# First mixture of experts: gathers into twelve places of the array of normalised rows, twelve issued ahead in place of seven into four

## The chip, the cores and the metric

The kernel runs on one core of one Trainium2 chip. The metric is the device time of one execution in microseconds; the number compared is the median of several executions. Lower is better.

## What is computed

A small model in one launch: 8 samples of 64 image patches and 128 text tokens, 192 channels, so 1536 token rows. Patch and token embedding, a recurrent layer of 3-vectors, a mixture of 8 experts (2 per token), linear attention, a second mixture of 8 experts. The change lies in the first mixture:

```python
for e in range(NUM_EXPERTS):          # EMB = 192, HID = 288
    h = jax.nn.gelu(flat_x @ w1[e] + b1[e], approximate=False)
    y = h @ w2[e] + b2[e]
    out = out + y * gates[:, e:e + 1]  # gates is 0 but for the token's 2 experts
```

`flat_x` are the rows after a layer norm.

## The kernel before

**Rows to experts.** All of the model lies on one core: 1536 rows are 12 blocks of 128 partitions (`NJ = 12`). A token goes to two experts, so there are 3072 pairs of token and expert. The kernel sorts them by expert into tiles of 128 rows that have one expert each: `NT = 31` tiles, some rows of them padding. The normalised rows stand in the on-chip array `xn` (12 places of 192 channels on 128 partitions). SyncE writes them to the DRAM table `xn_rows` (`xd[0]` in the code). GpSimd then issues an indirect DMA per tile (`gather`, line 729), which fetches the tile's 128 rows from that table by the indices `idxs` into one of `RING = 4` places of `xs`, a part of the buffer `reg3` (in the trace `reg<-xn_rows,idxs`).

**Work on a tile.** In the first expert stage (`experts(0, ...)`) TensorE does for each tile: two transposes of the gathered rows (`t_x`, line 1905), which wait for the gather; the product with the expert's first weights (`g1`, four matmuls of line 1928); three transposes of the activated rows (`t_h`, line 1951); the product with the second weights (`g2`, six matmuls of line 1969). It runs them skewed: loop step i holds `t_x(i+3)`, `t_h(i)`, `g1(i+2)` and `g2(i-1)`. ScalarE applies the activation, VectorE copies what leaves PSUM: transposed rows (line 1525), transposed activations (line 1550) and the result (line 1559), the last into one of `YRING = 8` places of `ys`, in `a1`. GpSimd then issues the tile's expert write (`scatter`, line 737), an indirect DMA from `ys` to the DRAM table `expert_rows`.

**The order on GpSimd.** Its instructions are written out by hand and run in that order: seven gathers ahead (`ahead = RING + 3`), then 31 steps that hold the gather of tile i + 7, while there is one, and the expert write of tile i. From the fifth on, a gather waits until the transposes of the tile four earlier have read its place (`tx_mm`). An expert write waits until VectorE has copied the result (`y_ev`).

**What follows.** When all 31 writes have landed, SyncE and ScalarE load the written rows back in token order into `xn` and `a1` (`load_acc`), and VectorE adds them to the residual (line 1617). The weights of the second mixture are loaded behind that load on SyncE's queue. The second mixture has the same structure with other numbers; its gathers are `l = 1` in the code below and keep four places.

Of the kernel before, what the change touches and what calls it, by code (L numbers as in the profile page):

```python
# [32 lines left out]
P = 128  # L33
B, NPATCH, NTXT, D = 8, 64, 128, 192
T = NPATCH + NTXT
NTOK = B * T
NJ = NTOK // P
NPJ = B * NPATCH // P
KC = 96
# [8 lines left out]
NT = NTOK * TOPK // P + NE - 1  # L48
# [11 lines left out]
PAIRS = sum(PBLK)  # L60
PAIR0 = T - 2 * PAIRS
RING = 4
NWARM = 12
YRING = 8
NV = 2
# [29 lines left out]
def build(nc, x, out):  # L95
    ctx = ExitStack()
    with ctx:
# [3 lines left out]
        def sem(name):  # L101
            return ctx.enter_context(nc.semaphore(name))
# [15 lines left out]
        D2 = DX + TOPK  # L118
        xd = [nc.dram_tensor(f"xn_rows{l}", [ROWS, w], F32, kind="Internal").ap() for l, w in enumerate((D, D2))]
# [256 lines left out]
        inv_mm = sem("inv_mm")  # L376
        route_done = sem("route_done"); idx2_ready = sem("idx2_ready"); land_ready = sem("land_ready"); turn_come = sem("turn_come")
        xs_ready = [sem(f"xs_ready{s}") for s in range(RING)]
        scat = [sem(f"scat{s}") for s in range(YRING)]
        tx_mm = sem("tx_mm"); tx_ev = sem("tx_ev"); g1_mm = sem("g1_mm"); act_done = sem("act_done")  # L380
        w1r_act = sem("w1r_act"); w2r_act = sem("w2r_act"); w1r_dve = sem("w1r_dve")
# [148 lines left out]
        def turns(l, i, ring):  # L530


            return l * sum(1 for n in range(NT) if n % ring == i % ring) + i // ring
# [89 lines left out]
        def _(pool):  # L623
# [98 lines left out]
            def expert_dma(l):  # L722

                def gather(i):

                    if i >= RING:

                        pool.wait_ge(tx_ev if l else tx_mm, l * NT + i - RING + 1)
                    pool.indirect_dma_start(xs[:, i % RING, 0:(D, D2)[l]], None, xd[l],  # L729
                                            bass.IndirectOffsetOnAxis(ap=idxs[:, i:i + 1], axis=0)  # L730
                                            ).then_inc(xs_ready[i % RING], 16)

                def scatter(i):

                    pool.wait_ge(y_ev, l * NT + i + 1)
                    if l == 0:
                        pool.indirect_dma_start(ybuf, bass.IndirectOffsetOnAxis(ap=idx2[:, i:i + 1], axis=0),  # L737
                                                ys[:, i % YRING, :], None).then_inc(scat[i % YRING], 16)
                        return
                    if i == 1:  # L740
                        pool.wait_ge(scat[0], 16 * (turns(l, 0, YRING) + 1))
                    if i >= 2:


                        landed = pool.value_load(land[0:1, i:i + 1], min_val=LAND[0], max_val=LAND[1])
                        pool.wait_ge(scat[(i - 1) % YRING], landed)
                        pool.sem_inc(turn_come, 1)
                        pool.wait_ge(scat[(i - 2) % YRING], 16 * (turns(l, i - 2, YRING) + 1))
                    pool.indirect_dma_start(out, bass.IndirectOffsetOnAxis(ap=idxs[:, i:i + 1], axis=0),  # L749
                                            ys[:, i % YRING, :], None, compute_op=ALU.add).then_inc(scat[i % YRING], 16)  # L750

                pool.wait_ge(xd_written, 16 * (3, 6)[l])
                pool.wait_ge(zero_done, 16 * 4)
                pool.wait_ge(route_done, l + 1)
                ahead = RING + (3, 2)[l]
                for i in range(ahead):
                    gather(i)
                if l:
                    pool.wait_ge(stored, 16)
                    pool.wait_ge(land_ready, 1)  # L760
                else:
                    pool.wait_ge(idx2_ready, 1)
                for i in range(NT):
                    if i + ahead < NT:
                        gather(i + ahead)
                    scatter(i)
# [1016 lines left out]
        def _(pe):  # L1783
# [106 lines left out]
            def experts(l, hid, hc, w1, w2, biased):  # L1890
# [7 lines left out]

                def t_x(i):

                    s = i % RING
                    pe.wait_ge(xs_ready[s], 16 * (turns(l, i, RING) + 1))
                    if l == 0:
                        for k in range(NK):
                            ins = nc.tensor.transpose(bank[s % 2][0:KC, k * P:(k + 1) * P],  # L1905
                                                      xs[:, s, k * KC:(k + 1) * KC], ident)
                    else:


                        if i >= 2:  # L1910
                            pe.wait_ge(tx_ev, NT + (i if i > 2 else 1))
                        dst = two_banks[X_BANKS[i == 1]]
                        for k in range(NK3):
                            for a in range(2):
                                rs = slice(64 * a, 64 * a + 64)
                                ins = nc.tensor.transpose(
                                    dst[:, a, 64 * k:64 * k + 64],
                                    xs[rs, s, 64 * k:64 * k + P],
                                    con[rs, C_ID + 64 * a:C_ID + 64 * a + 64])
                    ins.then_inc(tx_mm, 1)  # L1920
# [548 lines left out]
```

## Time and profile before

| | us |
|---|---|
| median of 3 executions | 447.68 |
| range of the 3 | 447.43 to 450.7 |
| the profiled execution | 448.95 |
| its span, first to last instruction | 447.1 |

The profiled execution has 1.85 us around its span and lies 1.27 us above the median. The times of rows in the trace are microseconds from the start of the span. The trace has gathers and expert writes on GpSimd at the time in which the engine prepares the transfer; the transfer itself ends later.

### The profile page before, as it was taken

The page shows a single profiled execution, that of the slowest core. Times are in us where ns is not written, and L with a number is a line of the kernel's source. Part 1 is how long each engine was busy: PE and PEld are TensorE (multiplying, and loading weights), DVE is VectorE, ACT ScalarE, POOL GpSimd, SP SyncE. Part 2 cuts the span into 40 slices and gives each one's busy share as a digit, 9 for nine tenths or more (in the row PEclk, how much of TensorE's full clock was granted, in tenths as well). Part 3 has the DMA queues.
Part 4 walks back from the last instruction along what each step waited for, and adds up shares of the span by engine and source line. Part 5 has one row for each costly group of instructions (what it writes and reads, how often), then busy time and mean ns, then how long its engine had stood idle before and what let it go on. Part 6 is the DMA issues. An engine that isn't in the chain of part 4 may idle for free.

```text
span 447.1 us, 10299 instructions
## 1 busy us (share of the span) xinstructions
PE 409.8 (92%) x3599; PEld 326.6 (73%) x3608; DVE 291.1 (65%) x1358; ACT 197.3 (44%) x374; POOL 225.9 (51%) x266
## 2 busy tenths in 40 slices
PE   9999998989788999999879889868999999999991
PEld 5653755637436989898647669536999999999991
DVE  6689999999882444544386258995656556556541
ACT  1487845441651111111045104655656656656650
POOL 5303797797045677776500001426465665765442
PEclk9999699999986999999999999999999999999998
DMA  8519200010222122222299991192323333333322
GB/s 238 99 32 258 62 1 2 1 36 1 84 80 72 60 73 81 81 71 72 81 272 232 237 241 42 49 200 75 57 44 57 60 54 65 53 55 60 44 20 27
DMA packets 39226, 38.33 MB, mean 86 GB/s; under 512 B 7568, under 2 KB 36356, under 8 KB 39176
## 3 DMA queue, kind: packets, MB, share of 16 engines
q1 hardware_dynamic: 27958, 22.35, 21.7%
q0 software_dynamic: 9312, 14.03, 15.3%
q10 hardware_dynamic: 1906, 1.30, 1.0%
q8 instruction: 30, 0.49, 0.5%
q14 instruction: 20, 0.16, 0.1%
HBM read 27.29 MB, written 10.37 MB: 84 GB/s over the span
## 4 chain that ended last, share of the span: by engine, by line
PE 62%; DMA 14%; DVE 11%; issue 4%; ACT 4%; POOL 4%; POOLq 1%; DVEq 0%; ACTq 0%
DMA out<-a,idxs 11%; PE bank L1942 8%; PE bank L1976 7%; PE bank L1928 7%; PE bank L1969 6%; PE bank L2022 4%; POOL reg L698 3%; PE bank L1790 2%; PE bank L1951 2%; ACT xn L825 2%; PE bank L2217 2%; PE bank L1905 2%; PE bank L2252 1%; PE bank L1805 1%; DMA reg<-xn_rows,idxs 1%
## 5 line engine op out<-in xcount | busy, mean ns | idle before, releaser
L729 POOL DMA_INDIRECT reg<-xn_rows,idxs x62 | 60.6, 977 | 29.9 <-issue 14.6
L749 POOL DMA_INDIRECT out<-a,idxs x31 | 50.2, 1619 | 49.5 <-DMA out<-a,idxs 39.2
L1942 PE MATMUL bank<-reg,xT 64*128 64x128 f32 x1116 | 69.2, 275 | 0.2 <-DVE reg L1535 0.2
L1976 PE MATMUL bank<-reg 64*128 64x192 f32 x744 | 65.9, 323 | 1.1 <-DVE a L1562 1.1
L1942 PEld LDWEIGHTS bank<-reg,xT 64*128 64x128 f32 x1116 | 65.2, 188 | 0.4 <-DVE reg L1535 0.4
L1976 PEld LDWEIGHTS bank<-reg 64*128 64x128 f32 x744 | 60.0, 187 | 1.3 <-issue 1.3
L1036 ACT ACTIVATE reg<-reg 128x1152 f32 x31 | 36.1, 1163 | 33.8 <-PE bank L1976 33.8
L1790 PE MATMUL bank<-con 128*128 128x512 bf16 x184 | 48.3, 419 | 1.2 <-issue 0.9
L1561 DVE TENSOR_SCALAR a<-bank,gs 128x192 f32<-128x192 f32 x31 | 13.0, 418 | 54.6 <-PE bank L1976 54.6
L1015 ACT ACTIVATE reg<-bank 128x288 f32<-128x288 f32 x31 | 12.7, 410 | 68.9 <-PE bank L1928 68.9
L737 POOL DMA_INDIRECT expert_rows<-a,idx x31 | 30.6, 987 | 15.6 <-DVE a L1559 8.0
L1790 PEld LDWEIGHTS bank<-con 128*128 128x128 bf16 x193 | 20.2, 108 | 25.0 <-issue 9.2
L1928 PE MATMUL bank<-reg,xTs 96*128 (+1 forms) x124 | 37.5, 427 | 0.0
L1559 DVE COPY a<-bank 128x192 f32<-128x192 f32 x31 | 11.1, 358 | 39.4 <-PE bank L1969 39.4
L1969 PE MATMUL bank<-reg 96*128 x186 | 35.2, 325 | 0.0
L1969 PEld LDWEIGHTS bank<-reg 96*128 96x128 f32 x186 | 31.7, 189 | 3.1
L1535 DVE TENSOR_SCALAR reg<-bank,gb 128x128 f32<-128x128 f32 x93 | 32.3, 402 | 0.0
L778 POOL TENSOR_SCALAR onep<-rs 128x3 f32<-128x3 f32 x4 | 0.9, 228 | 55.4 <-DVE nm L1180 55.4
L698 POOL TENSOR_TENSOR reg<-reg 128x128 f32<-128x128 f32 x63 | 26.1, 458 | 5.2 <-PE bank L2096 5.0
L1928 PEld LDWEIGHTS bank<-reg,xTs 96*128 96x128 f32 (+1 forms) x124 | 22.5, 203 | 3.8
L1300 DVE TENSOR_REDUCE bank<-reg 128x6 f32<-128x24 f32 x176 | 24.0, 182 | 0.0
L1293 DVE TENSOR_TENSOR reg<-reg,bank 128x18 f32<-128x18 f32 x176 | 22.8, 171 | 0.1
(361 smaller groups left out, 786.7 us busy)
## 6 DMA issues: line engine op xcount, KB each, us to landing
reg<-in_w2b SPq DMA_DIRECT2D x8, 576.0 KB, 9.9
reg<-in_w1b SPq DMA_DIRECT2D x8, 288.0 KB, 9.9
reg<-in_w1a SPq DMA_DIRECT2D x8, 216.0 KB
reg<-in_w2a SPq DMA_DIRECT2D x8, 216.0 KB
xn_rows<-xn SPq DMA_DIRECT2D x4, 384.0 KB, 2.8
reg<-in_w1b SPq DMA_DIRECT2D x8, 192.0 KB, 8.0
xn_rows<-xn SPq DMA_DIRECT2D x1, 1152.0 KB, 7.0
out<-h SPq DMA_DIRECT2D x1, 1152.0 KB, 9.6
```

The costliest lines, as they stand in the source:

```text
L698: ins = nc.gpsimd.tensor_tensor(term[b % 2][k][:, 0:n, :, r, :], second[:, :, :, r, k:k + 1].to_broadcast([P, n, NCH, 4]), first[:, :, :, ...
L729: pool.indirect_dma_start(xs[:, i % RING, 0:(D, D2)[l]], None, xd[l], bass.IndirectOffsetOnAxis(ap=idxs[:, i:i + 1], axis=0)).then_inc(xs_ ...
L737: pool.indirect_dma_start(ybuf, bass.IndirectOffsetOnAxis(ap=idx2[:, i:i + 1], axis=0), ys[:, i % YRING, :], None).then_inc(scat[i % YRING ...
L749: pool.indirect_dma_start(out, bass.IndirectOffsetOnAxis(ap=idxs[:, i:i + 1], axis=0), ys[:, i % YRING, :], None, compute_op=ALU.add).then ...
L1036: nc.scalar.activation(w2r[:, p, :], w2b.rearrange("p e c n -> p (e c n)")[:, bass.ds(e * W2R, W2R)], ACT.Copy).then_inc(w2r_act, 1)
L1300: V.tensor_reduce(slot(t)[:, ch, 0:3], entries[:, ch], AX, ALU.add).then_inc(scan_self[half], 1)
L1535: ins = V.tensor_scalar(dst[:, k], src[:, :, 64 * k:64 * k + 64], gb2[:, 0, k:k + 1], gb2[:, 1, k:k + 1], ALU.mult, ALU.add)
L1790: MM(bank[bk][:, :], con[:, 0:P // 2].bitcast(BF16), con[:, 0:2 * P].bitcast(BF16), start=True, stop=True)
L1928: ins = MM(bank[2 + p][:, 0:hid], xTs[0:r, p, k, :], w1v[0:r, bass.ds(e * (NK * hid) + k * hid, hid)], start=(k == 0), stop=(k == NK - 1))
L1942: ins = MM(bank[2 + 2 * p + a][:, c * P:(c + 1) * P], w1r[rs, p, col:col + hc], xT64[rs, p, k, :], start=(c == 0 and k == 0), stop=(c == n ...
L1969: ins = MM(bank[6 + p][:, 0:D], hTs[0:r, p, c * P:(c + 1) * P], w2v[0:r, bass.ds(e * (nhc * D) + c * D, D)], start=(c == 0), stop=(c == nh ...
L1976: ins = MM(bank[6 + a][:, 0:D], hT2[rs, p, c * P:(c + 1) * P], w2r[rs, p, c * D:(c + 1) * D], start=(c == 0), stop=(c == nhc - 1))
```

## The change

For the first mixture the gathers go to `xn` itself, whose rows have been written to DRAM by then: tile i into place i mod 12 (`RING0 = NJ`). Each of the twelve places has its own semaphore; eight are new, four are those of the embedding gathers at the kernel's start, with the count that these left (`XS0_BASE`). GpSimd issues twelve gathers before the first expert write, with no wait among them but the first one's; from the thirteenth on a gather waits for the transposes of the tile twelve earlier. The transposes read `xn`. The second mixture keeps its four places in `xs` and its six gathers ahead.

```diff
--- before.py
+++ after.py
@@ -60,6 +60,7 @@
 PAIRS = sum(PBLK)
 PAIR0 = T - 2 * PAIRS
 RING = 4
+RING0 = NJ
 NWARM = 12
 YRING = 8
 NV = 2
@@ -376,6 +377,8 @@
         inv_mm = sem("inv_mm")
         route_done = sem("route_done"); idx2_ready = sem("idx2_ready"); land_ready = sem("land_ready"); turn_come = sem("turn_come")
         xs_ready = [sem(f"xs_ready{s}") for s in range(RING)]
+        xs0_ready = [sem(f"xs0_ready{s}") for s in range(RING0 - 4)] + gath
+        XS0_BASE = [0] * (RING0 - 4) + [16 * B // 4] * 4
         scat = [sem(f"scat{s}") for s in range(YRING)]
         tx_mm = sem("tx_mm"); tx_ev = sem("tx_ev"); g1_mm = sem("g1_mm"); act_done = sem("act_done")
         w1r_act = sem("w1r_act"); w2r_act = sem("w2r_act"); w1r_dve = sem("w1r_dve")
@@ -723,10 +726,16 @@
 
                 def gather(i):
 
+                    if l == 0:
+                        if i >= RING0:
+                            pool.wait_ge(tx_mm, i - RING0 + 1)
+                        pool.indirect_dma_start(xn[:, i % RING0, :], None, xd[0],
+                                                bass.IndirectOffsetOnAxis(ap=idxs[:, i:i + 1], axis=0)
+                                                ).then_inc(xs0_ready[i % RING0], 16)
+                        return
                     if i >= RING:
-
-                        pool.wait_ge(tx_ev if l else tx_mm, l * NT + i - RING + 1)
-                    pool.indirect_dma_start(xs[:, i % RING, 0:(D, D2)[l]], None, xd[l],
+                        pool.wait_ge(tx_ev, NT + i - RING + 1)
+                    pool.indirect_dma_start(xs[:, i % RING, :], None, xd[1],
                                             bass.IndirectOffsetOnAxis(ap=idxs[:, i:i + 1], axis=0)
                                             ).then_inc(xs_ready[i % RING], 16)
 
@@ -752,7 +761,7 @@
                 pool.wait_ge(xd_written, 16 * (3, 6)[l])
                 pool.wait_ge(zero_done, 16 * 4)
                 pool.wait_ge(route_done, l + 1)
-                ahead = RING + (3, 2)[l]
+                ahead = (RING0, RING + 2)[l]
                 for i in range(ahead):
                     gather(i)
                 if l:
@@ -1898,14 +1907,14 @@
 
                 def t_x(i):
 
-                    s = i % RING
-                    pe.wait_ge(xs_ready[s], 16 * (turns(l, i, RING) + 1))
                     if l == 0:
+                        pe.wait_ge(xs0_ready[i % RING0], XS0_BASE[i % RING0] + 16 * (i // RING0 + 1))
                         for k in range(NK):
-                            ins = nc.tensor.transpose(bank[s % 2][0:KC, k * P:(k + 1) * P],
-                                                      xs[:, s, k * KC:(k + 1) * KC], ident)
+                            ins = nc.tensor.transpose(bank[i % 2][0:KC, k * P:(k + 1) * P],
+                                                      xn[:, i % RING0, k * KC:(k + 1) * KC], ident)
                     else:
-
+                        s = i % RING
+                        pe.wait_ge(xs_ready[s], 16 * (turns(0, i, RING) + 1))
 
                         if i >= 2:
                             pe.wait_ge(tx_ev, NT + (i if i > 2 else 1))
```

The order on GpSimd where the first expert stage begins, before: the gathers are line 729 (three behind the first without a wait, four with one), the expert write is line 737.

```order
L729 DMA reg3<-xn_rows0,idxs 128x192 [waits route_done,zero_done,xd_written]
L729 DMA reg3<-xn_rows0,idxs 128x192 x3
L729 DMA reg3<-xn_rows0,idxs 128x192 [waits tx_mm] x3
L729 DMA reg3<-xn_rows0,idxs 128x192 [waits tx_mm,idx2_ready]
L737 DMA expert_rows<-a1,idx2 7168x192 [waits y_ev]
L729 DMA reg3<-xn_rows0,idxs 128x192 [waits tx_mm]
```

The same place after the change: gathers are line 732, the expert write line 746.

```order
L732 DMA xn<-xn_rows0,idxs 128x192 [waits route_done,zero_done,xd_written]
L732 DMA xn<-xn_rows0,idxs 128x192 x11
L732 DMA xn<-xn_rows0,idxs 128x192 [waits tx_mm,idx2_ready]
L746 DMA expert_rows<-a1,idx2 7168x192 [waits y_ev]
L732 DMA xn<-xn_rows0,idxs 128x192 [waits tx_mm]
```

Twelve gathers now stand ahead of the row that waits for `tx_mm` and `idx2_ready`, and one gather more, the thirteenth, ahead of the first expert write; before, eight stood ahead of it.

The order on TensorE from the transposes of tile 3 (`t_x(3)`) to those of tile 4, before:

```order
L1905 MATMUL bank<-con,reg3 96x128 [waits xs_ready3]
L1905 MATMUL bank<-con,reg3 96x128
L1951 MATMUL bank<-con,reg3 96x128 [waits act_done]
L1951 MATMUL bank<-con,reg3 96x128 x2
L1928 ISA [waits tx_ev]
L1928 MATMUL bank<-reg2,xTs 128x288
L1928 ISA
L1928 MATMUL bank<-reg2,xTs 128x288
L1897 TENSOR_LOAD et
L1897 ISA x2
L1905 MATMUL bank<-con,reg3 96x128 [waits xs_ready0]
L1905 MATMUL bank<-con,reg3 96x128
```

After the change:

```order
L1913 MATMUL bank<-con,xn 96x128 [waits xs0_ready3]
L1913 MATMUL bank<-con,xn 96x128
L1960 MATMUL bank<-con,reg3 96x128 [waits act_done]
L1960 MATMUL bank<-con,reg3 96x128 x2
L1937 ISA [waits tx_ev]
L1937 MATMUL bank<-reg2,xTs 128x288
L1937 ISA
L1937 MATMUL bank<-reg2,xTs 128x288
L1906 TENSOR_LOAD et
L1906 ISA x2
L1913 MATMUL bank<-con,xn 96x128 [waits xs0_ready4]
L1913 MATMUL bank<-con,xn 96x128
```

The instructions and their order are the same; the transposes read `xn` in place of `reg3`, and tile 4 waits for a semaphore of its own place in place of that of tile 0's.

## Rows read from the trace of the kernel before

**Rows 1.** The page, part 1: busy time, share of the span, instructions.

```profile
PE 409.8 (92%) x3599; PEld 326.6 (73%) x3608; DVE 291.1 (65%) x1358; ACT 197.3 (44%) x374; POOL 225.9 (51%) x266
```

**Rows 2.** Busy time by stretch of the first expert stage (timeline windows), with TensorE's granted clock.

```profile
137.00:142.00 5.00, 5.00 (x16) 3.55 (x15) 0.89 (x3) 0.82 (x2) 3.21 (x4) 0.50 0.28 81
142.00:147.00 5.00, 5.00 (x29) 4.32 (x28) 2.48 (x7) 0.82 (x2) 0.97 (x2) 0.90 0.10 28
147.00:207.00 60.00, 60.00 (x362) 53.88 (x361) 27.60 (x74) 9.84 (x24) 45.98 (x47) 1.00 0.25 77
207.00:217.00 10.00, 10.00 (x62) 9.14 (x60) 4.64 (x12) 1.23 (x3) 5.06 (x7) 1.00 0.15 49
```

**Rows 3.** Timeline of TensorE: start, length, what ran, idle time before.

```profile
135.29 0.42 PE L1905 MATMUL bank<-con,reg 128*96 128x128 f32 x2 [1.52 <-DMA reg<-xn_rows,idxs]
136.56 0.67 PE L1905 MATMUL bank<-con,reg 128*96 128x128 f32 x2 [0.85 <-DMA reg<-xn_rows,idxs]
137.01 2.13 PE L1928 MATMUL bank<-reg,xTs 96*128 x4
...
143.63 0.38 PE L1905 MATMUL bank<-con,reg 128*96 128x128 f32 x2
...
153.63 0.38 PE L1905 MATMUL bank<-con,reg 128*96 128x128 f32 x2
...
208.67 0.39 PE L1905 MATMUL bank<-con,reg 128*96 128x128 f32 x2
```

**Rows 4.** Who waited for whom, 100 to 222 us: total, times, longest.

```profile
PE bank L1905 <- DMA reg<-xn_rows,idxs: 2.4, 2, 1.5
```

**Rows 5.** Timeline of GpSimd, start of the stage and its last gather.

```profile
132.58 1.04 POOL L729 DMA_INDIRECT reg<-xn_rows,idxs  x1 [3.90 <-DVEq L1497]
133.93 0.95 POOL L729 DMA_INDIRECT reg<-xn_rows,idxs  x1 [0.30 <-issue]
...
140.18 0.95 POOL L729 DMA_INDIRECT reg<-xn_rows,idxs  x1 [0.30 <-issue]
142.67 0.94 POOL L729 DMA_INDIRECT reg<-xn_rows,idxs  x1 [1.55 <-PE bank L1905]
146.97 1.01 POOL L737 DMA_INDIRECT expert_rows<-a,idx  x1 [3.35 <-DVE a L1559]
148.29 0.98 POOL L729 DMA_INDIRECT reg<-xn_rows,idxs  x1 [0.30 <-issue]
...
204.84 0.97 POOL L729 DMA_INDIRECT reg<-xn_rows,idxs  x1 [0.30 <-issue]
```

**Rows 6.** Timeline of GpSimd, last expert writes.

```profile
206.12 0.99 POOL L737 DMA_INDIRECT expert_rows<-a,idx  x1 [0.30 <-issue]
207.41 0.99 POOL L737 DMA_INDIRECT expert_rows<-a,idx  x1 [0.31 <-issue]
209.50 0.96 POOL L737 DMA_INDIRECT expert_rows<-a,idx  x1 [1.10 <-DVE a L1559]
...
216.90 0.97 POOL L737 DMA_INDIRECT expert_rows<-a,idx  x1 [0.34 <-DVE a L1559]
218.17 0.97 POOL L737 DMA_INDIRECT expert_rows<-a,idx  x1 [0.30 <-DMA expert_rows<-a,idx]
```

**Rows 7.** Timeline of VectorE: first, second and last copy of expert rows.

```profile
146.33 0.36 DVE L1559 COPY a<-bank 128x192 f32<-128x192 f32 x1 [1.40 <-PE bank L1969]
...
148.83 0.36 DVE L1559 COPY a<-bank 128x192 f32<-128x192 f32 x1 [1.35 <-PE bank L1969]
...
217.26 0.36 DVE L1559 COPY a<-bank 128x192 f32<-128x192 f32 x1 [0.64 <-PE bank L1969]
```

**Rows 8.** The line of the expert writes: time from issue to landing.

```profile
DMA to landing us min/median/max: 2.3/2.4/4.1
```

**Rows 9.** The chain that ended last, end of the stage.

```profile
218.17 2.36 DMA expert_rows<-a,idx
...
220.71 3.61 DMA a<-expert_rows
```

## The prediction

> **What bounds the kernel now.** I read the page first: TensorE is busy for 92% of the span, GpSimd for 51% [rows 1]. That is a mean over stages, and the change touches one of them, from the first gather at 132.58 us [rows 5] to the load of the written expert rows at 220.71 us [rows 9]. So I read the busy time by stretches of it [rows 2], then the timelines of the three engines that hand tiles to each other.
>
> The stretches say that TensorE has no gap from 137 us to 217 us: 5.00 of 5.00, 5.00 of 5.00, 60.00 of 60.00 and 10.00 of 10.00 us. From 147 us its granted clock is 1.00. Its pace is its own work: the transposes of tile 4 start at 143.63 and those of tile 30 at 208.67 [rows 3], 65.04 us for 26 tiles, 2.50 us a tile. The one place where TensorE waits for a gather is the start. The list of waits has 2.4 us in two waits [rows 4]; the timeline shows them ahead of tiles 0 and 1, 1.52 and 0.85 us [rows 3]. No wait for a gather is listed for the other 29 tiles.
>
> GpSimd comes next. Gather 8 starts at 148.29 and gather 30 at 204.84 [rows 5], 56.55 us for 22 steps of a gather and a write, 2.57 us a step, so 1.285 us an issue. It is slower than TensorE by 0.07 us a tile while it has gathers to issue. How near does that bring it to the edge? A gather takes 2.71 us (132.58 to 135.29, tile 0) or 2.63 us (133.93 to 136.56, tile 1) from its start to the transposes that waited for it [rows 3, 5]. With 2.71 us, gather 8 is there at 151.00 and is wanted at 153.63: 2.6 us to spare. Gather 30 is there at 207.55 and is wanted at 208.67: 1.1 us to spare. So the gathers run closer and closer, but they never arrive late in this execution.
>
> At the end of the stage GpSimd has caught up: write 25, at 209.50 us, had to wait 1.10 us for VectorE's copy [rows 6]. The last write goes out at 218.17, behind the last copy, which ended at 217.26 + 0.36 = 217.62 [rows 7], and behind write 29 at 216.90 [rows 6]. The chain goes on through its landing, 2.36 us, to the load at 220.71 [rows 9].
>
> **The change, part by part.** *Gathers 0 to 6.* They go out as before, one each 1.25 us (133.93 to 140.18 is 5 steps of 1.25 [rows 5]). Gathers 0 and 1, the two that TensorE waits for, have no wait for a place before and none after, and stand first in the queue both times. Saving: 0.
>
> *Gather 7.* It waited 1.55 us for the transposes of tile 3 [rows 5]. The wait goes. What is late next? Nothing: the tile is wanted by TensorE in loop step 4, at about 143.63 + 3 x 2.50 = 151.1 us, and gather 7 was there at 142.67 + 2.71 = 145.4. Saving: 0.
>
> *Gathers 8 to 12 ahead of the first write.* This is what the change adds on a queue. Gather 11 now starts at 133.93 + 10 x 1.25 = 146.43, gather 12 at about 147.7 (its wait, for the transposes of tile 0, was over at about 136), and write 0 at 147.7 + 1.28 = 149.0. Before it started at 146.97 [rows 5], so it is 2.0 us later. Its data were ready at 146.33 + 0.36 = 146.69 [rows 7].
>
> *The writes behind it.* They go on at 2.57 us a tile while the data come at 2.50, until gather 30 has gone out, which now stands ahead of write 18. Write 18 starts at 149.0 + 18 x 2.57 = 195.3; its data are ready at 146.69 + 18 x 2.50 = 191.7. So the writes are at most 3.6 us late. From there GpSimd has only writes, 1.29 us apart (206.12 to 207.41 [rows 6]): write 19 at 196.5, write 20 at 197.8, write 21 at 199.1, and the data of tile 21 are ready at 199.2. From write 21 on, nine tiles before the end, GpSimd waits for the data again, and the last writes stand where they stood. Cost at the end of the stage: 0.
>
> *Who could feel late writes in between?* Only VectorE, whose copy of tile i + 8 needs the place of tile i in `ys`. That copy comes 8 x 2.50 = 20.0 us behind the copy of tile i. A write is at most 3.6 us late, starts about 0.3 us behind its data and lands at most 4.1 us later [rows 8], together 8.0 us. 12 us are left; no wait. ScalarE and SyncE wait for all writes at the end, where nothing has moved.
>
> *The later gathers.* Gather 30 now goes out at 195.3 - 1.3 = 194.0 and is wanted at 208.67: the 1.1 us to spare become about 12. This is cover, and TensorE has no idle time there to give back. Saving in this execution: 0. The bound for other executions: if gathers are late by as much as they were early, 1.1 us, so much would come back.
>
> *The place itself.* The gathers write 128 rows of 192 channels as before and TensorE's transposes read the same shape; no row of before has them on `xn` in this stage. The nearest rows are the transposes of lines 1905 themselves, 0.38 us a pair [rows 3]. I take no difference, because shape, type and count of instructions are the same.
>
> *The five more gathers beside VectorE's copies.* A gather that starts without VectorE's copies beside it takes 0.95 us on GpSimd, one among them 0.97 to 0.98 [rows 5]. Five times 0.03 us is 0.15 us, all ahead of write 21 and so within the time that GpSimd catches up. 0.
>
> The sum is 0 for the stage and for the span: 447.1 us, with 1.85 us around it 448.95 for an execution like the profiled one. That one lies 1.27 us above the median. For a median I forecast **447.6 us**, between the two lower executions of before, 447.43 and 447.68, which agree within 0.25 us.
>
> **The rivals.** *Faster, at the start.* A reader who looks at the gathers' waits for a place would say: issue them earlier, and TensorE starts earlier and at full clock. Two things are to be had there: the 2.4 us of waits [rows 4], and the granted clock, which is 0.50 (1.2 of 2.4 GHz) from 137 to 142 us, behind those waits, where it is 1.00 from 147 us [rows 2]. At full clock these 5.0 us of work would take 2.5. Together 4.9 us, so 442.8 us. Against it speaks that the waits are those of tiles 0 and 1, whose gathers come no earlier; the first waits for VectorE's indices [rows 5]. I give it 2 in 100. The Trainium skill has this rule in DMA: Bandwidth & Descriptors (section Rules for kernel authors): issue the DMA early, compute, and wait for it late, so that the fixed cost is hidden. By it the time would be this rival's; the trace shows that the five gathers which now come earlier were already hidden.
>
> *Faster, at the tail.* In the executions without a profile the gathers could come a little later than here, and TensorE could wait for the last few. The 0.07 us a tile that GpSimd loses would have to be 0.12 for gather 30 to be 1.1 us later. If TensorE then waited as much again, 1.1 us would be saved: 446.6 us. For it: the three executions of before range over 3.3 us. Against it: the profiled one is not among the fastest and shows no such wait. 8 in 100; within 1% either way.
>
> *Slower, at the writes.* Twelve gathers now delay the first write, and the writes have to catch up before the last tile. The place is GpSimd's queue; the price is its time for an issue. All 62 issues start at 132.58, and the last must start by 218.17: 85.6 us, or 1.38 us an issue if GpSimd never waited. The rows give 1.25 to 1.29. Above 1.38 us the last write is late; at 1.45 us an issue it is 62 x 0.07 = 4.3 us late, so 452 us. For it: GpSimd's issues do get longer beside other work, from 0.95 to 0.99 [rows 5, 6]. Against it: these same issues, with the same neighbours, ran at 1.285 us through the whole stage. 4 in 100.
>
> *It does not do what it says.* If the gathers that share a semaphore with the embedding's gathers, or the thirteenth, waited for something else than meant, the stage would run as before, or TensorE would stop at tile 8. The order shows twelve gathers in a row and TensorE's instructions unchanged, so I give it 1 in 100, with no change of the time.
>
> **How the numbers follow.** About 1% of the time, 4.5 us, is what a measurement of this kernel can tell from no change. My forecast of no change has 85 in 100, the tail 8, the start 2, the late writes 4, the change without effect 1. Faster by over 1% is the start alone, 0.02; slower by over 1% is the late writes, 0.04; within 1% is the rest, 0.94. The range takes in the tail's 446.6 and the spread of executions: two of the three of before are 0.25 us apart, the profiled one 1.5 us above the lowest, the third more. I take 446.2 to 449.0.
>
> **What would show it right or wrong.** In the trace after the change TensorE waits for gathers ahead of tiles 0 and 1 alone, about 1.5 and 0.9 us, and has no other idle time to the end of the stage; its granted clock is 0.50 between 137 and 142 us as before. GpSimd has eleven gathers behind the first at 1.25 us, no wait of 1.55 us, and the first write at about 149.0. Writes wait for VectorE again from about write 21, at 199 us. The last write starts at about 218.2 and the load of the written rows at 220.7. The prediction is wrong if TensorE's waits for tiles 0 and 1 change, if its pace is not 2.50 us a tile, or if the writes have not caught up by tile 30.

## The result, and the profile after

The changed kernel takes 456.3 us (median of 10 executions, 452.12 to 458.29) against 450.57 us for the kernel before, measured beside it on the same chip (10 executions). The ratio is 1.0134 [1.0088, 1.018] (a 95% interval): slower by 1.3%. Ratios leave out slow executions, over 1.5% above the fastest of the same kernel, here one of the kernel before (455.61 us), so they are not quite those of the medians. No change was forecast, 447.6 us, and slower by over 1% had 4 in 100.

The profiled execution after takes 457.14 us, its span 454.6 us, 7.5 us more than before. The page shows that no engine has over 0.2 us more work; TensorE's busy time, which stands first, is even 0.7 us lower [rows 1]:

```profile
PE 409.1 (90%) x3599; PEld 326.0 (72%) x3608; DVE 291.0 (64%) x1358; ACT 197.5 (43%) x374; POOL 226.1 (50%) x266
```

So the 7.5 us are idle time, and the question is where. I begin with the stage that was changed. Busy time by stretch, with TensorE's granted clock third from the end, answers to [rows 2]:

```profile
134.00:138.00 4.00, 3.33 (x13) 1.16 (x11) 0.87 (x2) 0.00 (x0) 3.05 (x4) 0.88 0.20 53
138.00:142.00 4.00, 3.96 (x21) 3.07 (x22) 1.97 (x5) 0.82 (x2) 3.08 (x4) 1.00 0.27 74
142.00:147.00 5.00, 5.00 (x31) 4.41 (x30) 2.04 (x5) 1.23 (x3) 3.78 (x5) 1.00 0.27 79
147.00:207.00 60.00, 60.00 (x362) 53.92 (x361) 27.60 (x72) 9.86 (x24) 44.73 (x46) 1.00 0.25 77
```

TensorE again has no gap from 142 to 207 us. Its clock is 1.00 from 138 us on, where it was 0.50 from 137 to 142 us before. The timeline of TensorE, as in [rows 3]:

```profile
132.51 4.40 PE L1799 MATMUL bank<-con 128*128 128x512 bf16 x14
137.36 0.42 PE L1913 MATMUL bank<-con,xn 128*96 128x128 f32 x2 [0.45 <-DMA xn<-xn_rows,idxs]
138.04 0.42 PE L1913 MATMUL bank<-con,xn 128*96 128x128 f32 x2 [0.25 <-DMA xn<-xn_rows,idxs]
...
142.18 0.38 PE L1913 MATMUL bank<-con,xn 128*96 128x128 f32 x2
...
207.18 0.38 PE L1913 MATMUL bank<-con,xn 128*96 128x128 f32 x2
```

Tiles 0 and 1 are the only ones it waits for, and from tile 4 (142.18) to tile 30 (207.18) are 65.00 us, 2.50 us a tile as before. The list of waits, 100 to 222 us, says the same (answers to [rows 4]):

```profile
PE bank L1913 <- DMA xn<-xn_rows,idxs: 0.7, 2, 0.5
```

GpSimd's timeline, answering to [rows 5] and [rows 6]: the first gathers, the thirteenth, the first write, then gather 30 (195.51) and the writes behind it, of which write 24 (205.52) is the first that waits long for VectorE again.

```profile
134.03 1.04 POOL L732 DMA_INDIRECT xn<-xn_rows,idxs  x1 [3.90 <-DVEq L1506]
135.38 0.95 POOL L732 DMA_INDIRECT xn<-xn_rows,idxs  x1 [0.30 <-issue]
...
149.17 0.95 POOL L732 DMA_INDIRECT xn<-xn_rows,idxs  x1 [0.30 <-issue]
150.42 1.02 POOL L746 DMA_INDIRECT expert_rows<-a,idx  x1 [0.30 <-DVE a L1568]
...
195.51 0.97 POOL L732 DMA_INDIRECT xn<-xn_rows,idxs  x1 [0.30 <-issue]
196.78 0.99 POOL L746 DMA_INDIRECT expert_rows<-a,idx  x1 [0.30 <-issue]
...
203.20 0.97 POOL L746 DMA_INDIRECT expert_rows<-a,idx  x1 [0.30 <-issue]
205.52 0.97 POOL L746 DMA_INDIRECT expert_rows<-a,idx  x1 [1.34 <-DVE a L1568]
...
216.69 0.97 POOL L746 DMA_INDIRECT expert_rows<-a,idx  x1 [0.30 <-DMA expert_rows<-a,idx]
```

From the first gather to the last write are 216.69 - 134.03 = 82.66 us, against 218.17 - 132.58 = 85.59 us before [rows 5, 6]. The stage that was changed did not get longer. The span is 7.5 us longer in other places, which the starts of marked instructions divide up: +1.45 us ahead of the first gather, -2.93 in the stage, +4.06 from its last write to the first gather of the second mixture, +0.50 in that mixture, +4.42 behind the last output write.

The last of these is the one that came back whenever the loss did, as the runs below show. The last instruction of GpSimd is a DRAIN that stands at the end of each engine's program (line 97 before, 98 after; the kernel's code has no such call). SyncE has waited by then for the last output write to land and meets the other engines behind it. The lines of that place, kernel before (duration in ns, then the start):

```profile
L97 POOLq DRAIN  x1: 4886/4886/4886, 442.0 to 442.0; - x1
L97 SPq COMPARE_BRANCH  x1: 38/38/38, 445.9 to 445.9; - x1
```

and the changed kernel:

```profile
L98 POOLq DRAIN  x1: 9289/9289/9289, 445.1 to 445.1; - x1
L98 SPq COMPARE_BRANCH  x1: 38/38/38, 448.9 to 448.9; - x1
```

SyncE's branch comes when it has seen all output writes landed: 3.9 and 3.8 us after the drain began. Before, the drain ends 1.0 us later (442.0 + 4.89 = 446.9). After, it goes on to 454.4, 5.5 us behind the landing, when the output writes have all landed. SyncE's waits from 380 us on show what the program's end waits for; before:

```profile
SPq L97 <- PEq L97: 1.0, 1, 1.0
```

after:

```profile
SPq L98 <- PEq L98: 5.5, 1, 5.5
```

The releaser that these rows name is TensorE's sequencer, but its own drain ended at 441.5 us in the changed kernel; the one that is late is GpSimd.

### The profile page after: what moved, and what is told of

Same layout as the page of the kernel before. It is cut to its first block, busy times and chain, and to the rows that moved or that the text cites. A ratio compares the mean times of both kernels' runs of the same rounds, so it can differ in the third digit from the quotient of the medians.

```text
span 454.6 us, 10299 instructions
## 1 busy us (share of the span) xinstructions
PE 409.1 (90%) x3599; PEld 326.0 (72%) x3608; DVE 291.0 (64%) x1358; ACT 197.5 (43%) x374; POOL 226.1 (50%) x266
## 4 chain that ended last, share of the span: by engine, by line
PE 47%; DMA 28%; DVE 10%; issue 6%; ACT 4%; POOL 3%; POOLq 1%; ACTq 1%; SPq 0%; DVEq 0%
DMA out<-a,idxs 22%; PE bank L1937 7%; PE bank L1978 6%; PE bank L2031 4%; POOL reg L701 3%; PE bank L1799 3%; PE bank L1960 2%; PE bank L2226 2%; PE bank L1951 2%; DMA a<-expert_rows 2%; ACT xn L834 2%; PE bank L1913 1%; PE bank L1985 1%; PE bank L2233 1%; PE bank L2261 1%
## 5 line engine op out<-in xcount | busy, mean ns | idle before, releaser
L1799 PE MATMUL bank<-con 128*128 128x512 bf16 x184 | 49.6, 426 | 1.3 <-issue 1.1
L738 POOL DMA_INDIRECT reg<-xn_rows,idxs x31 | 30.6, 988 | 15.8 <-issue 8.2
L732 POOL DMA_INDIRECT xn<-xn_rows,idxs x31 | 29.9, 965 | 13.0 <-issue 7.3
L1937 PE MATMUL bank<-reg,xTs 96*128 (+1 forms) x124 | 35.3, 406 | 0.0
L1937 PEld LDWEIGHTS bank<-reg,xTs 96*128 96x128 f32 (+1 forms) x124 | 21.1, 190 | 3.5 <-issue 0.2
```

The lines of the kernel that those rows point to most:

```text
L732: pool.indirect_dma_start(xn[:, i % RING0, :], None, xd[0], bass.IndirectOffsetOnAxis(ap=idxs[:, i:i + 1], axis=0)).then_inc(xs0_ready[i % ...
L738: pool.indirect_dma_start(xs[:, i % RING, :], None, xd[1], bass.IndirectOffsetOnAxis(ap=idxs[:, i:i + 1], axis=0)).then_inc(xs_ready[i % R ...
L1799: MM(bank[bk][:, :], con[:, 0:P // 2].bitcast(BF16), con[:, 0:2 * P].bitcast(BF16), start=True, stop=True)
L1937: ins = MM(bank[2 + p][:, 0:hid], xTs[0:r, p, k, :], w1v[0:r, bass.ds(e * (NK * hid) + k * hid, hid)], start=(k == 0), stop=(k == NK - 1))
```

## The experiments

Seventeen kernels and the changed one again, each with one profile. The drain is read from the profile. Each ratio is to the kernel before, measured beside it on the same chip. The diffs show the lines that matter; the counts and waits that go with another semaphore are left out.

| run | what the gathers of the first / second mixture count on | drain, us | ratio |
|---|---|---|---|
| kernel before | ring's 4 / ring's 4 | 4.89 | |
| changed kernel | 8 new and 4 old / ring's 4 | 9.29 | 1.0134 [1.0088, 1.018] |
| e1_after_again | as the changed kernel | 9.29 | 1.0069 [1.003, 1.0107] |
| e2_ahead7 | as the changed kernel | 9.13 | 1.0104 [1.0065, 1.0143] |
| e3_four12 | ring's 4 / ring's 4 | 4.84 | 1.0022 [0.9985, 1.006] |
| e4_sems | ring's 4 / ring's 4 | 4.91 | 1.0011 [0.9975, 1.0048] |
| e5_place | ring's 4 / ring's 4 | 4.85 | 0.9968 [0.9934, 1.0002] |
| e6_semuse | 8 new and 4 old / ring's 4 | 9.13 | 1.0184 [1.0134, 1.0233] |
| e7_eight_old | ring's 4 and 4 old / ring's 4 | 8.80 | 1.014 [1.01, 1.0179] |
| e8_fewer | ring's 4 / ring's 4 | 5.22 | 0.9997 [0.9958, 1.0036] |
| e9_four_new | 4 new / ring's 4 | 8.06 | 1.0067 [1.0022, 1.0113] |
| e10_eight_first | ring's 4 and 4 new / ring's 4 | 8.72 | 1.0133 [1.0055, 1.0212] |
| e11_eight_both | ring's 4 and 4 new / the same 8 | 4.94 | 1.0023 [0.9986, 1.006] |
| e12_gath | 4 old / ring's 4 | 8.06 | 1.0043 [0.999, 1.0095] |
| e13_same_twelve | 8 new and 4 old / the same 12 | 5.70 | 1.0007 [0.9957, 1.0057] |
| e14_first_four | ring's 4, the first four gathers on 4 new / ring's 4 | 4.70 | 1.0009 [0.9959, 1.0059] |
| e15_last_four | ring's 4, the last four on 4 new / ring's 4 | 8.06 | 1.0107 [1.0056, 1.0159] |
| e16_writes | ring's 4 / ring's 4; the first mixture's writes on 8 new as well | 8.80 | 1.0139 [1.0081, 1.0197] |
| e17_g12_15 | ring's 4, gathers 12 to 15 on 4 new / ring's 4 | 8.13 | 1.0054 [1.0014, 1.0095] |
| e18_g20_23 | ring's 4, gathers 20 to 23 on 4 new / ring's 4 | 9.04 | 1.0089 [1.0041, 1.0137] |

"Old" are the four semaphores of the embedding gathers at the kernel's start. The drains fall into two groups, 4.70 to 5.70 us and 8.06 to 9.29 us, with nothing between. All ratios of the first group lie between 0.997 and 1.002, all of the second between 1.004 and 1.018.

Up to the drain the groups do not separate: it starts at 441.8 to 445.8 us in the twelve profiles with a long drain and at 442.0 to 444.6 in the eight with a short one. Against the kernel before, the long drains add 3.2 to 4.4 us, 0.7 to 1.0% of the time. In e6_semuse and e7_eight_old the whole loss is larger than their 0.9% (the intervals begin at 1.3 and 1.0%); what the rest of it is, no run shows.

### Order, places, numbers of semaphores

The first four runs ask which part of the change it is: the order on GpSimd, the places with their semaphores, or only that eight more semaphores exist and shift the numbers of those declared after them.

**e1_after_again**: the changed kernel, unaltered.

> The changed kernel once more, unaltered. If what made it slower belongs to the program, it is again about 1.3% (6 us) slower than the kernel before, and its profile again has a long drain of GpSimd at the end (9.3 us against 4.9 before) and a late last load of expert rows. If those were chance of one execution, the ratio is within 0.5% of 1 and the drain is anywhere between.

The loss came again, about half as large (1.0069, the intervals overlap), and so did the drain, 9.29 us. The way from the last write of the stage to the second mixture was long again too, 87.42 us after 88.51 (84.45 before); the part on the prediction comes back to it.

**e2_ahead7**: the changed kernel, seven gathers ahead.

```diff
-                ahead = (RING0, RING + 2)[l]
+                ahead = (7, RING + 2)[l]
```

> The changed kernel, but with seven gathers ahead in place of twelve, so that the expert writes start as early as in the kernel before; the gathers still go to twelve places of xn with their own semaphores. Theory order (late writes and early gathers cost the time): ratio to before 1.00. Theory place (xn as the target, or the eight more semaphores, costs it): 1.013, like the changed kernel.

**e3_four12**: the kernel before, twelve gathers ahead into its four places.

```diff
-                ahead = RING + (3, 2)[l]
+                ahead = (12, RING + 2)[l]
```

> The kernel before with its four places in xs, but twelve gathers ahead of the first write. Gathers 4 to 11 wait for the transposes, so the first write starts about 8 us late and the writes catch up at about write 26. Theory order: slower than before by 1.3% or more. Theory place or semaphores: ratio 1.00.

e2_ahead7 has the old order and is slow, 1.0104, with 9.13 us of drain; e3_four12 has the new order and is not, 1.0022, with 4.84 us. In e3_four12 the first write starts 21.0 us behind the first gather, later than the changed kernel's 16.4. So neither the order on GpSimd nor the late writes cost anything that shows (at most 0.6% by the interval).

**e4_sems**: the kernel before with eight semaphores that nothing uses.

```diff
+        spare = [sem(f"spare{s}") for s in range(8)]
         scat = [sem(f"scat{s}") for s in range(YRING)]
```

> The kernel before with eight unused semaphores put where the change puts its eight new ones, so that all later semaphores have the same numbers as in the changed kernel. Theory semaphores: slower by about 1.3%, with the long drain of GpSimd at the end. Theories order and place: ratio 1.00 and a drain of about 4.9 us.

1.0011 and 4.91 us: that they exist costs nothing that shows. What is left is the places in `xn` or the use of other semaphores.

### The place or the semaphores

**e5_place**: the kernel before, gathers of the first mixture into four places of `xn`.

```diff
-                    pool.indirect_dma_start(xs[:, i % RING, 0:(D, D2)[l]], None, xd[l],
+                    pool.indirect_dma_start(xs[:, i % RING, :] if l else xn[:, i % RING, :], None, xd[l],
...
-                                                      xs[:, s, k * KC:(k + 1) * KC], ident)
+                                                      xn[:, s, k * KC:(k + 1) * KC], ident)
```

> The place alone: the gathers of the first mixture go into four places in the array of normalised rows, with the four semaphores, the order and the seven gathers ahead that the kernel before has. If the place costs (theory P), GpSimd's drain at the program's end reads some 9.2 us in place of 4.9, the first gather starts some 1.4 us later, and the ratio is 1.007 to 1.013. If the eight more semaphores that GpSimd's DMAs count on cost (theory S), the drain stays at 4.8 to 4.95 us and the ratio is 1.00.

The drain of e5_place:

```profile
L97 POOLq DRAIN  x1: 4851/4851/4851, 442.7 to 442.7; - x1
```

The ratio is 0.9968. So theory P, that the place costs, falls.

**e6_semuse**: the kernel before, its places and its order, with the changed kernel's semaphores.

```diff
+        xs0_ready = [sem(f"xs0_ready{s}") for s in range(8)] + gath
...
-                                            ).then_inc(xs_ready[i % RING], 16)
+                                            ).then_inc(xs_ready[i % RING] if l else xs0_ready[i % 12], 16)
```

> The semaphores alone: the kernel before with its four places and its order, but the gathers of the first mixture count in turn on twelve semaphores (eight new ones and the four of the first rows' gathers), as in the changed kernel. 24 semaphores in place of 16 are then counted on by GpSimd's DMAs. By theory S the drain at the end is 9.1 to 9.3 us and the ratio 1.007 to 1.013; by theory P the drain stays at 4.9 us and the ratio is 1.00.

The drain of e6_semuse:

```profile
L97 POOLq DRAIN  x1: 9126/9126/9126, 444.6 to 444.6; - x1
```

Not an instruction of GpSimd is different from the kernel before but the semaphore that 31 gathers count on, and 4.2 us more drain and 1.8% follow (TensorE waits for the same semaphores). The cost of the change is there, though the drain is only about half of this run's 1.8%.

**e7_eight_old**: the changed kernel with eight places, on semaphores that are in use anyway.

```diff
-RING0 = NJ
+RING0 = 8
...
-        xs0_ready = [sem(f"xs0_ready{s}") for s in range(RING0 - 4)] + gath
+        xs0_ready = xs_ready + gath
```

> The changed kernel with eight places in the array of normalised rows and eight gathers ahead, on the eight semaphores that are there already (four of the first rows' gathers, four of the ring), so that GpSimd's DMAs count on 16 as before the change. By theory S the drain is 4.9 us and the ratio 1.00 (the order is nearly the changed kernel's, which e3_four12 shows to cost nothing); by theory P it is 9.2 us and the ratio 1.007 to 1.013.

**e8_fewer**: the kernel before, the embedding gathers on the ring's four semaphores.

```diff
-        gath = [sem(f"gath{q}") for q in range(4)]
...
+        gath = xs_ready = [sem(f"xs_ready{s}") for s in range(RING)]
```

> The kernel before with the four semaphores of the first rows' gathers left out: those gathers count on the ring's four, so that GpSimd's DMAs count on 12 in place of 16. By theory S, at (9.29 - 4.87) / 8 = 0.55 us a semaphore, the drain at the end falls from 4.9 to some 2.7 us, or as far as the last write's landing 3.5 us after its start lets it, 3.6 to 4.9, and the ratio is 0.995 to 1.00. By theory P nothing changes: drain 4.9 us, ratio 1.00.

Theory S, that each semaphore in use has its price, missed both. e7_eight_old uses 16 as before and has 8.80 us and 1.014; e8_fewer uses 12 and has 5.22 us where less than 4.9 was expected. It is not the number. That theory P's 9.2 us nearly came in e7_eight_old does not revive it: e5_place has the place and a short drain.

### Which use of a semaphore

Three theories were left for the next four runs: N, the number in use during one mixture; G, the old semaphores used again for the first mixture (where they are not the ring's own, as in e8_fewer); D, the two mixtures' gathers on different sets.

**e9_four_new** and **e12_gath**: the first mixture's gathers on four other semaphores, new or old ones (`gath` in place of `xs0_ready`).

```diff
-                                            ).then_inc(xs_ready[i % RING], 16)
+                                            ).then_inc((xs0_ready, xs_ready)[l][i % RING], 16)
```

> The kernel before, but the gathers of the first mixture count on four new semaphores and those of the second on the ring's own: 20 semaphores in all, 12 in use during the first mixture (four and the writes' eight). What makes GpSimd's drain long has three candidates left. Theory N (16 or more in use by its DMAs during one mixture make it long, 12 do not): drain 4.8 to 5.2 us, ratio 1.00. Theory G (the semaphores of the first rows' gathers are used again): 4.8 to 5.2 us, ratio 1.00. Theory D (the two mixtures' gathers count on different sets): 8.8 to 9.3 us, ratio 1.007 to 1.018.

> The kernel before, but the gathers of the first mixture count on the four semaphores of the first rows' gathers and those of the second on the ring's own: 16 in all as before, 12 in use during the first mixture. Theory N: drain 4.8 to 5.2 us, ratio 1.00. Theory G and theory D: 8.8 to 9.3 us, ratio 1.007 to 1.018.

**e10_eight_first** and **e11_eight_both**: eight semaphores, in the first mixture or in both.

```diff
+        xs8 = xs_ready + [sem(f"xs0_ready{s}") for s in range(4)]
...
-                                            ).then_inc(xs_ready[i % RING], 16)
+                                            ).then_inc(xs_ready[i % RING] if l else xs8[i % 8], 16)
```

In e11_eight_both the gathers of both mixtures count on `xs8[i % 8]`.

> The kernel before, but the gathers of the first mixture count in turn on the ring's four semaphores and four new ones, those of the second on the ring's four: 20 in all, 16 in use during the first mixture. Theory N: drain 8.8 to 9.3 us, ratio 1.007 to 1.018. Theory G: 4.8 to 5.2 us, ratio 1.00. Theory D: 8.8 to 9.3 us, ratio 1.007 to 1.018.

> The kernel before, but the gathers of both mixtures count in turn on the same eight semaphores (the ring's four and four new ones): 20 in all, 16 in use during either mixture. Theory N: drain 8.8 us or more, ratio 1.007 to 1.018. Theory G: 4.8 to 5.2 us, ratio 1.00. Theory D: 4.8 to 5.2 us, ratio 1.00.

8.06, 8.72, 4.94 and 8.06 us (e9, e10, e11, e12): theory D has the group right in all four, N and G are each wrong in some. D's sizes were off: 8.06 (twice) and 8.72 us lie below the 8.8 to 9.3 expected, and the ratios of e9_four_new and e12_gath, 1.0067 and 1.0043, below 1.007. e10_eight_first and e11_eight_both use the same 20 semaphores, with the same gathers on them in the first mixture. The one that uses all eight again in the second mixture has the short drain. Their drains, e10_eight_first and then e11_eight_both:

```profile
L97 POOLq DRAIN  x1: 8717/8717/8717, 445.3 to 445.3; - x1
L97 POOLq DRAIN  x1: 4943/4943/4943, 444.6 to 444.6; - x1
```

The ratio of e12_gath, 1.0043 [0.999, 1.0095], does not by itself tell it from no change; its drain does, 8.062 us, the same as in e9_four_new and e15_last_four.

### The change with the cause taken out

**e13_same_twelve**: the changed kernel, all of it, but the second mixture counts on the same twelve.

```diff
-                                            ).then_inc(xs_ready[i % RING], 16)
+                                            ).then_inc(xs0_ready[i % RING0], 16)
...
-                        pe.wait_ge(xs_ready[s], 16 * (turns(0, i, RING) + 1))
+                        pe.wait_ge(xs0_ready[i % RING0], XS0_BASE[i % RING0] + 16 * (turns(l, i, RING0) + 1))
```

> The changed kernel, all of it, but the gathers of the second mixture count on the same twelve semaphores as the first's, where the changed kernel has them count on the ring's four; their places stay the ring's. Theory D (a long drain comes from the two mixtures' gathers counting on different sets): drain 4.8 to 5.2 us, ratio 1.00 to 1.003. Theory N (16 or more semaphores in use during a mixture) and every theory in which the twelve places cost: drain 8.8 us or more, ratio 1.007 to 1.018.

Its drain, and the landing that SyncE saw:

```profile
L98 POOLq DRAIN  x1: 5696/5696/5696, 442.7 to 442.7; - x1
L98 SPq COMPARE_BRANCH  x1: 38/38/38, 446.6 to 446.6; - x1
```

SyncE's wait at the end:

```profile
SPq L98 <- PEq L98: 1.8, 1, 1.8
```

450.45 us against 450.5, ratio 1.0007 [0.9957, 1.0057], and 3.6 us of the drain are gone; 5.70 us is 0.5 above the range expected, and why is open. Places, order and waits are the changed kernel's, so its loss lay in the semaphores, as far as an interval of 0.5% either way can tell. This also settles the start. In the profile of e13_same_twelve the first gather starts at 133.92 us, as late as in the changed kernel, and in those of e5_place, e8_fewer and e14_first_four, ratios 0.997 to 1.001, at 133.91, 135.73 and 135.22. The first gather's time goes from execution to execution and is no part of the loss.

### How wide the rule is

**e14_first_four**, **e15_last_four**, **e17_g12_15**, **e18_g20_23**: the kernel before, four gathers of the first mixture on four new semaphores, one each. The edit of e14_first_four; the others name other gathers.

```diff
-                                            ).then_inc(xs_ready[i % RING], 16)
+                                            ).then_inc(xs0_ready[i] if l == 0 and i < 4 else xs_ready[i % RING], 16)
```

> The kernel before, but gathers 0 to 3 of the first mixture count on four new semaphores, one each; all others of both mixtures on the ring's four. If any gather on a semaphore that is not used again makes the drain long (theory D, wide): 8.06 us as in e9_four_new, ratio 1.004 to 1.007. If only use near the first mixture's end does (theory D, late): 4.8 to 5.2 us, ratio 1.00.

> The kernel before, but gathers 27 to 30 of the first mixture count on four new semaphores, one each; all others of both mixtures on the ring's four. Theory D, wide or late: drain 8.06 us as in e9_four_new, ratio 1.004 to 1.007. If it takes as many gathers as a whole mixture has: 4.8 to 5.2 us, ratio 1.00.

**e16_writes**: the kernel before, the first mixture's writes on sixteen semaphores.

```diff
-                                                ys[:, i % YRING, :], None).then_inc(scat[i % YRING], 16)
+                                                ys[:, i % YRING, :], None).then_inc(scat16[i % 16], 16)
```

> The kernel before, but the writes of the first mixture count in turn on sixteen semaphores (the eight that are there and eight new ones), those of the second on the eight; the gathers are left as they are. If what counts is any of GpSimd's DMAs on semaphores that the second mixture doesn't use, the drain is 8.1 to 8.8 us and the ratio 1.004 to 1.013; if it is the gathers alone, 4.8 to 5.2 us and 1.00.

> The kernel before, but gathers 12 to 15 of the first mixture count on four new semaphores, one each; 100 to 106 of GpSimd's transfers follow them. Gathers 0 to 3 (120 to 123 follow) gave a drain of 4.7 us, gathers 27 to 30 (70 to 76 follow) 8.06 us. If what decides is whether a semaphore was in use in the steady part of the first mixture, where a gather and a write alternate, 8.06 us; if it is a distance that ends before 100 transfers, 4.7 to 5.2 us.

> The kernel before, but gathers 20 to 23 of the first mixture count on four new semaphores, one each; 84 to 90 of GpSimd's transfers follow them. If the steady part decides, 8.06 us; if a distance does, 8.06 us where it is over 90 transfers, 4.7 to 5.2 us where it is under 84.

The drain of e14_first_four:

```profile
L97 POOLq DRAIN  x1: 4698/4698/4698, 443.3 to 443.3; - x1
```

of e15_last_four:

```profile
L97 POOLq DRAIN  x1: 8062/8062/8062, 445.8 to 445.8; - x1
```

and of e16_writes:

```profile
L97 POOLq DRAIN  x1: 8799/8799/8799, 442.6 to 442.6; - x1
```

Four transfers out of the 132 that GpSimd issues (8 + 4 x 31) are enough, writes count like gathers, and the first four gathers do not count. Gathers 12 to 15 and 20 to 23 do, with 8.13 and 9.04 us in e17_g12_15 and e18_g20_23. The embedding gathers, the oldest of all and alone on their four semaphores in the kernel before, fit that: e8_fewer, which takes these semaphores away, has no shorter drain. If a number of transfers draws the border, it lies between 100 and 120 before the last one: 100 to 106 follow gathers 12 to 15, 120 to 123 follow gathers 0 to 3. Whether it is that, the time or the alternation of gathers and writes is open, and so is what the drain does in the 3 to 4 us. Some sizes missed what was expected: the drain of e18_g20_23 (8.06 us expected), and the ratios of e15_last_four and e16_writes, 1.0107 and 1.0139, which lie above their ranges.

## Why the prediction was wrong

*The step that failed* is the sum: "The sum is 0 for the stage and for the span". The zero of the stage held: what the stage shows in this profile is not the change's, as told below. The step from stage to span did not, because one part of the change had no term at all. The diff gives the twelve places twelve semaphores and leaves the second mixture on the ring's four; the prediction spoke of semaphores only in the rival that the change does not do what it says. That term is the drain, 9.29 - 4.89 = 4.4 us, 1.0% of 450.57 us, within both intervals of the changed kernel (0.9 to 1.8% and 0.3 to 1.1%). The level was off as well: the forecast took 447.68 us, the median of three executions, for the kernel before, which had 450.57 in the ten beside the changed one. So 2.9 us of the distance from 447.6 to 456.3 are not the change's.

*Gathers 0 to 6 and gather 7.* As forecast. Twelve gathers go out 1.25 us apart behind the first, and the wait of 1.55 us [rows 5] is gone, with no gain.

*The writes.* Write 0 was forecast 149.0 - 132.58 = 16.4 us after the first gather and came 150.42 - 134.03 = 16.4 us after it; write 18 was forecast at 62.7 and came at 196.78 - 134.03 = 62.75. Catching up was forecast for write 21 and came with write 24, because the data were earlier: TensorE's clock was 1.00 where 0.50 was taken over from [rows 2]. The last write came when its data did.

*TensorE's waits for tiles 0 and 1* were forecast at 1.5 and 0.9 us and were 0.45 and 0.25. A change there was to be a sign that the prediction is wrong; it came, but it is not where the time went. Keep-busy matmuls (line 1799) ran until 136.91 us ahead of the first. Before, they (line 1790) ended at 133.77:

```profile
132.74 1.03 PE L1790 MATMUL bank<-con 128*128 128x512 bf16 x4
```

From 132 to 134 us the granted clock was 0.50 in the changed kernel's profile and 1.00 before, so the half clock fell on these matmuls in place of the first tiles. The shorter waits gained nothing, as the transposes of tile 0 start 3.33 us behind the first gather, 2.71 before. The clock did: from there to tile 4 are 4.82 us, 8.34 before, and with it the stage is 2.9 us shorter in this execution. It is not the change's: e2_ahead7, with the changed places, takes 85.57 us from the first gather to the last write, as long as before, and e8_fewer, with the old places and the old order, 82.59.

*The place itself* was taken at no difference: e5_place shows it, 0.9968 [0.9934, 1.0002].

*The rival "slower at the writes"* gave 452 us and the right sign with a mechanism that did not occur, so the sign was luck. It needed 1.38 us an issue by the prediction (1.40, as 62 starts have 61 steps between them, so 1.45 us would be 2.9 us late and not 4.3). Writes and gathers ran at (195.51 - 151.74) / 34 = 1.287 us, 34 issues from gather 13 to gather 30. What spoke for it, issues that grow from 0.95 to 0.99 us, set gathers beside writes; gathers alone go from 0.95 to 0.98 [rows 5]. e3_four12 shows no cost of late writes.

*The rival "faster, at the start"* priced a half clock from 137 to 142 us at 2.5 us. The changed execution had full clock there, and its stage is 2.9 us shorter; by the paragraph on TensorE's waits the earlier gathers did not bring that. e13_same_twelve, which has all of the change but its semaphores, is at 1.0007.

*The later way to the second mixture* is 4.06 us longer in this profile. The places and the semaphores do not bring it: e2_ahead7 has both and takes 84.83 us (84.45 before). Half of it comes with no part of the change but unused semaphores, 86.58 us in e4_sems. Why the two profiles of the changed kernel have the longest of all, 88.51 and 87.42, is open; e13_same_twelve, with the same order and places, has 86.01. In the chain that ended last of the changed kernel the load of the written rows takes 8.39 us, where [rows 9] has 3.61.

```profile
216.69 2.36 DMA expert_rows<-a,idx
219.72 2.07 ACTq L549
221.82 8.39 DMA a<-expert_rows
```

## What to carry to other kernels

List what a diff does to every resource it names, semaphores among them, and give each a term, also one that is paid far from the edit: here at the last instruction of the program. When a kernel's GpSimd transfers run through several phases, try letting the phases count on the same semaphores, and compare the drain at the program's end first when a change that moves nothing in its stage costs a per cent. Where one profile differs in several places, ask a second kernel or execution which of them repeats, before one is explained.

## What the runs showed of the hardware

GpSimd's drain at the end of the program is not of fixed length in these kernels. It lasts 4.70 to 5.22 us in seven kernels and 5.70 in one, and ends 0.8 to 1.8 us behind the last landing, when each semaphore that its transfers counted on from gather 12 of the first mixture on is counted on again in the second; four that only gathers 0 to 3 counted on do not matter, and between gathers 3 and 12 no run tells. It lasts 8.06 to 9.29 us, and ends 4.2 to 5.5 us behind the last landing, when some of them (four are enough) are not. Its length does not follow their number: four gave 8.06 to 9.04 us in seven kernels, eight gave 8.80 (e16_writes) and twelve 9.13 to 9.29. Semaphores that are only declared do not lengthen it (4.91 us), and the number in use does not tell the groups apart (12 to 20 in the short group, 16 to 24 in the long one).
